# Attention and expert blocks on one core: the row maxima six chunks later, one unit kind paired, work moved off VectorE

**Trace summary.** How to read it: one execution, slowest core, us unless ns; L and a number is a source line. 1 busy time by engine, 2 the same in 40 slices (tenths; PEclk the granted TensorE clock), 3 DMA queues, 4 the chain that set the end, 5 groups by cost and what they waited for, 6 DMA issues and landing times.

```text
span 926.1 us, 27217 instructions
## 1 busy us (share of the span) xinstructions
PE 780.1 (84%) x8012; PEld 430.1 (46%) x8012; DVE 715.9 (77%) x1794; ACT 634.8 (69%) x1350; POOL 552.0 (60%) x829
## 2 busy tenths in 40 slices
PE   1378788888878788799999999999999999998973
PEld 0123343343434344455555555655655655554552
DVE  3187999998878789688888888788788788797531
ACT  1216778787767677677877877877877877877740
POOL 4655667676644334356666666666666657655454
PEclk9999999999989999899999999999999999999996
DMA  6943342433433345556656656756656657654210
GB/s 189 318 127 109 115 128 91 138 94 114 125 95 117 116 138 154 175 169 179 197 176 185 206 162 189 208 159 193 200 157 200 197 151 205 191 159 139 87 56 6
DMA packets 189942, 141.55 MB, mean 153 GB/s; under 512 B 9508, under 2 KB 178596, under 8 KB 189876
## 3 DMA queue, kind: packets, MB, share of 16 engines
q1 hardware_dynamic: 187604, 139.43, 50.0%
q10 hardware_dynamic: 2272, 1.31, 0.5%
HBM read 99.50 MB, written 40.42 MB: 151 GB/s over the span
## 4 chain that ended last, share of the span: by engine, by line
POOL 34%; issue 26%; PE 19%; DVE 13%; POOLq 3%; DMA 2%; ACT 2%; SPq 0%; DVEq 0%; ACTq 0%
DVE nmax L824 6%; PE ps_c L925 5%; PE ps_t L951 4%; POOL parts L547 4%; POOL rem L546 4%; POOL z L594 2%; POOL z L593 2%; PE ps_m L1040 2%; POOL resid L613 2%; POOL h2t L587 2%; POOL h2t L588 2%; PE ps_f L1055 2%; POOL rstd_r L540 2%; PE ps_s L955 1%; POOL z L602 1%
## 5 line engine op out<-in xcount | busy, mean ns | idle before, releaser
L824 DVE TENSOR_REDUCE nmax<-ps_s 128x2 f32<-128x512 f32 x768 | 504.7, 681 | 86.5 <-PE ps_s L955 84.3
L651 ACT ACTIVATE prob<-ps_t 128x512 f32<-128x512 f32 x768 | 429.8, 600 | 119.7 <-PE ps_t L951 113.1
L951 PE MATMUL ps_t<-qst,kst 64*128 64x256 bf16 x1536 | 267.2, 276 | 61.9 <-DVE nmax L824 56.4
L955 PE MATMUL ps_s<-kst,qst 64*128 64x256 bf16 x1536 | 274.6, 282 | 9.3 <-DVE nmax L824 5.3
L925 PE MATMUL ps_c<-prob,vx 128*32 128x256 f32 x3072 | 210.3, 392 | 0.0
L951 PEld LDWEIGHTS ps_t<-qst,kst 64*128 64x128 bf16 x1536 | 97.4, 94 | 237.6 <-DVE nmax L824 110.9
L925 PEld LDWEIGHTS ps_c<-prob,vx 128*32 128x32 f32 x3072 | 83.0, 110 | 68.4 <-issue 31.7
L955 PEld LDWEIGHTS ps_s<-kst,qst 64*128 64x128 bf16 x1536 | 96.6, 95 | 24.2 <-DVE nmax L824 14.1
L546 POOL TENSOR_TENSOR rem<-qk,parts 128x512 f32<-128x512 f32 x48 | 55.8, 1162 | 51.9 <-ACT parts L708 51.9
L1055 PE MATMUL ps_f<-y1T,wp 128*128 128x256 f32 x256 | 73.1, 410 | 5.9 <-ACT hid L685 4.6
L533 POOL TENSOR_TENSOR veps_f<-mv_f,epsc 128x2 f32<-128x2 f32 x32 | 6.2, 195 | 114.6 <-DVE mv_f L763 114.6
(11 more groups left out here) (129 smaller groups left out, 1150.9 us busy)
## 6 DMA issues: line engine op xcount, KB each, us to landing
qst<-qk_s SPq DMA_DIRECT2D x48, 512.0 KB, 3.9
kst<-qk_s SPq DMA_DIRECT2D x48, 512.0 KB, 5.1
wp<-wp_d SPq DMA_DIRECT2D x32, 579.0 KB, 4.2
qk_s<-parts SPq DMA_DIRECT2D x96, 192.0 KB, 2.0
qk_s<-parts SPq DMA_DIRECT2D x96, 128.0 KB, 2.0
rows<-row_d SPq DMA_DIRECT2D x32, 384.0 KB, 4.7
wq<-wq_d SPq DMA_DIRECT2D x32, 193.0 KB, 3.0
mod<-mod_s SPq DMA_DIRECT2D x16, 384.0 KB, 7.3
```

Of the source, the lines that this page charges most:

```text
L651: a.activation(prob[:, c % 8], ps_t[c % 2][:], ACT.Exp, scale=SCALE).then_inc(s_exp, 1)
L824: ve.tensor_reduce(nmax[:, (m if c >= LAG else m + 1) % 2, :, j], ps_s[c % 2][:].rearrange("p (t k) -> p t k", t=NT), AX.X, ALU.max, negat ...
L951: scored = te.matmul(ps_t[c % 2][:, t * S:(t + 1) * S], kst[m][rows_o, r, t * P:(t + 1) * P], qst[m][rows_o, r], start=True, stop=True)
L955: last = te.matmul(ps_s[c % 2][:, t * S:(t + 1) * S], qst[i][rows_o, r, t * P:(t + 1) * P], kst[i][rows_o, r], start=True, stop=True)
```

**Timings so far.**

| what | value |
|---|---|
| device time, median of three | 928.3 us |
| the profiled execution: its time, its span | 927.94 us, 926.1 us |
| TensorE matmuls busy | 780.1 us (84%) |
| VectorE busy | 715.9 us (77%) |
| ScalarE busy | 634.8 us (69%) |
| GpSimd busy | 552.0 us (60%) |
| granted TensorE clock, mean | 0.978 |
| chain that ended last, by engine | GpSimd 34%, issue 26%, TensorE 19%, VectorE 13% |
| nmax, 768 reductions | 504.7 us, 681 ns each |
| prob, 768 exponentials | 429.8 us, 600 ns each |
| the two stores of the maxima's lanes, issued by ScalarE, 96 issues | 622 ns each |
| loads of qst and kst, 512 KB each, issue to landing | 3.9 and 5.1 us |
| loads of mod, 384 KB each, issue to landing | 7.3 us |

**Reference program.**

```python
x = L0_attn_hidden_states                      # (16, 256, 128)
mod = (_silu(L0_c) @ L0_wmod).reshape(L0_c.shape[0], 6, 1, -1)
sa, ca, ga, sb, cb, gb = (mod[:, 0], mod[:, 1], mod[:, 2], mod[:, 3], mod[:, 4], mod[:, 5])
ga = (2 * (ga >= 0) - 1) * jnp.maximum(jnp.abs(ga), 0.25)
gb = (2 * (gb >= 0) - 1) * jnp.maximum(jnp.abs(gb), 0.25)
h = _layernorm(x, axis=-1) * (1 + ca) + sa
x = x + ga * _L0_attn_ref(h, ...)
h = _layernorm(x, axis=-1) * (1 + cb) + sb
x = x + gb * _L0_ffn_ref(h, ...)

# _L0_attn_ref(x)
xn = (x - mu) / jnp.sqrt(var + EPS) * ln_gamma + ln_beta
qkv = jnp.einsum('bsh,oh->bso', xn, W_qkv) + b_qkv
scores = jnp.einsum('bhqd,bhkd->bhqk', q, k) / jnp.sqrt(jnp.asarray(HD, x.dtype))
probs = jax.nn.softmax(scores, axis=-1)
ctx = jnp.einsum('bhqk,bhkd->bhqd', probs, v)
return x + jnp.einsum('bsh,oh->bso', ctx, W_out) + b_out

# _L0_ffn_ref(x): each expert layer attends, adds, normalises, and runs 128 -> 512 -> 128 with relu
gate_logits = x.mean(axis=1) @ gate_w.T + gate_b
_, top_idx = jax.lax.top_k(gate_logits, K)     # K = 2 of E = 4
...
return jnp.einsum('be,ebsd->bsd', gate_weights * mask, expert_outs)
```

**Patch.** The lag of the maxima goes from 3 chunks to 9, so that the last maxima of a unit are taken in chunk 8 of the step ahead of its scores instead of chunk 2. The transposed maxima leave the bank ps_m for the free half of ps_p, and SyncE instead of ScalarE issues the two transfers of the maxima's lanes, behind the stack loads of the same step. GpSimd splits queries and keys one step later, at the head of its step and not at its end. In steps of kind a the chunks are now paired as in kind f, the gate of the residual is multiplied into the output weights by GpSimd (woga) instead of into the product by VectorE, and the token sums come from ScalarE's copy instead of a reduction of VectorE. The rows of mod are loaded one for each step instead of all at the start, and most slots of both tables move.

```diff
--- before.py
+++ after.py
...
-LAG = 3
+LAG = 9
...
-    "v": 0, "last quad": 1, "context back": 2, "max turn": 5, "context turn": 7, "h turn": 8, "q, k": 11,
-    "out": 13, "x turn": 14,
-    "x norm": 0, "context": 1, "max row": 4, "max lanes": 7, "h out": 7, "context out": 11, "q out": 11,
-    "k out": 12, "x out": 14,
-    "vx": 1, "divide": 3, "h sums": 4, "h norm": 6, "norm": 7, "x sums": 12, "residual": 13, "sums": 15,
-    "sums join": 15, "token sums": 15,
+    "last quad": 0, "context back": 5, "v": 7, "context turn": 7, "h turn": 9, "max turn": 10, "q, k": 10,
+    "out": 13, "x turn": 15,
+    "x norm": 0, "context": 3, "context out": 7, "h out": 9, "max row": 11, "q out": 11, "k out": 13,
+    "x out": 15,
+    "norm": 1, "h sums": 4, "divide": 5, "vx": 7, "h norm": 8, "x sums": 12, "residual": 13, "sums": 14,
+    "sums join": 15,
...
-    "last quad": 1, "v": 2, "context back": 2, "x turn": 4, "max turn": 6, "hidden 0": 6, "context turn": 7,
-    "q, k": 10, "hidden 1": 10, "out": 15, "ffn 0": 15, "ffn 1": 15,
-    "context": 1, "x out": 4, "max row": 7, "context out": 7, "max lanes": 9, "relu 0": 9, "q out": 11,
-    "k out": 13, "relu 1": 13,
-    "last residual": 0, "norm": 3, "vx": 5, "divide": 5, "last join": 6, "last norm": 9, "residual": 15,
+    "last quad": 1, "v": 1, "context back": 2, "x turn": 3, "hidden 0": 7, "q, k": 7, "context turn": 8,
+    "hidden 1": 10, "max turn": 11, "out": 15, "ffn 0": 15, "ffn 1": 15,
+    "context": 1, "x out": 3, "q out": 7, "relu 0": 9, "context out": 9, "max row": 11, "relu 1": 13,
+    "k out": 15,
+    "last residual": 0, "norm": 1, "last join": 4, "vx": 5, "divide": 6, "last norm": 7, "residual": 15,
...
+        self.mods = kind(6) == 'a' and (phase is not None or 0 <= u + 6)
...
+        woga = sb("woga", [P, 2, D])
...
-        mT = ps_m[0:2 * NH, 0:S // 2].bitcast(BF16)
+        mT = ps_p[0:2 * NH, S:S + S // 2].bitcast(BF16)
...
-            for i, (lo, hi) in enumerate(MOD_ROWS):
-                for b in range(lo, hi):
-                    sp.dma_start(mod[:, b].rearrange("p r d -> p (r d)"),
-                                 mod_s[b:b + 1, :].broadcast_to([P, 6 * D])).then_inc(s_mod[i], 16)
-                if i == 1:
-                    sp.dma_start(x[:, 4:B], xv[:, 4:B]).then_inc(s_x[1], 16)
+            def load_mod(b):
+                ge(sp, s_mod, 16 * b)
+                sp.dma_start(mod[:, bass.ds(b, 1)].rearrange("p b r d -> p (b r d)"),
+                             mod_s[bass.ds(b, 1), :].broadcast_to([P, 6 * D])).then_inc(s_mod, 16)
+            load_mod(0)
+            sp.dma_start(x[:, 4:B], xv[:, 4:B]).then_inc(s_x[1], 16)
...
+                if f.maxrow:
+                    sp.wait_ge(s_mrow, u + 2)
+                    for o in range(2):
+                        sp.dma_start(qst[(m + 1) % RING][P // 2 * o + SLOTS:P // 2 * o + LANES],
+                                     mrow[2 * PAIRS * o:2 * PAIRS * (o + 1)]).then_inc(s_mld, 16)
+                if f.mods:
+                    load_mod(u + 6)
...
-                    pool.wait_ge(s_qk, p + 1)
-                    first, second, third = (parts[:, m % 2, :, i] for i in range(PARTS))
+                    pool.wait_ge(s_qk, u + 4)
+                    first, second, third = (parts[:, (m + 3) % 2, :, i] for i in range(PARTS))
...
+                first_steps = isinstance(u, int) and u < 0
+                if f.stack and first_steps:
+                    split()
...
-                    if isinstance(u, int):
-                        for i, (lo, hi) in enumerate(MOD_ROWS):
-                            if p == lo:
-                                pool.wait_ge(s_mod[i], 16 * (hi - lo))
+                    pool.wait_ge(s_mod, 16 * (p + 1))
+                    alone(pool)
...
+                if f.stack and not first_steps:
+                    split()
+                if f.prep == 'a':
...
-                if f.tail == 'f':
-                    rsqrt("f", u - 2 - UA)
...
-                if f.ffn == 'a':
-                    pool.wait_ge(s_xh2, z + 1)
-                    ge(pool, s_xTe, z)
-                    alone(pool)
-                    ch.link(g.tensor_tensor(h2t[:], xh2[:], modrow(f.fb, CB), ALU.mult))
-                    alone(pool)
-                    g.tensor_tensor(h2t[:], h2t[:], modrow(f.fb, SB), ALU.add).then_inc(s_h2, 1)
+                if f.tail == 'f':
+                    rsqrt("f", u - 2 - UA)
...
+                if f.scores == 'a':
+                    ge(pool, s_op, u - 1)
+                    alone(pool)
+                    g.tensor_tensor(woga[:, m % 2], aw[:, 3 * D:4 * D], mod[:, bass.ds(u, 1), GA, :].rearrange("p b d -> p (b d)"),
+                                    ALU.mult).then_inc(s_woga, 1)
+                if f.prep == 'a':
+                    ch.link(g.tensor_tensor(z1[:], h[:], bc(arow[:, 1]), ALU.add))
+                    ch.link(g.tensor_tensor(z1[:], z1[:], modrow(f.pb, GA), ALU.mult))
+                    alone(pool)
+                    g.tensor_tensor(at(x, f.pb), z1[:], at(x, f.pb), ALU.add).then_inc(s_z, 1)
+                if f.ffn == 'a':
+                    pool.wait_ge(s_xh2, z + 1)
+                    ge(pool, s_xTe, z)
+                    alone(pool)
+                    ch.link(g.tensor_tensor(h2t[:], xh2[:], modrow(f.fb, CB), ALU.mult))
+                    alone(pool)
+                    g.tensor_tensor(h2t[:], h2t[:], modrow(f.fb, SB), ALU.add).then_inc(s_h2, 1)
+                if f.ahead == 'a':
+                    rsqrt("x", p + 2)
...
-                if f.prep == 'a':
-                    ch.link(g.tensor_tensor(z1[:], h[:], bc(arow[:, 1]), ALU.add))
-                    ch.link(g.tensor_tensor(z1[:], z1[:], modrow(f.pb, GA), ALU.mult))
-                    alone(pool)
-                    g.tensor_tensor(at(x, f.pb), z1[:], at(x, f.pb), ALU.add).then_inc(s_z, 1)
-                if f.ahead == 'a':
-                    rsqrt("x", p + 2)
-                if f.prep:
-                    split()
...
-                    if due(f.maxrow, "max lanes", c):
-                        act.wait_ge(s_mrow, q + 1)
-                        for o in range(2):
-                            act.dma_start(qst[(m + 1) % RING][P // 2 * o + SLOTS:P // 2 * o + LANES],
-                                          mrow[2 * PAIRS * o:2 * PAIRS * (o + 1)]).then_inc(s_mld, 16)
...
-                        a.activation(h2T[:, bass.ds(f.fb, 1)].rearrange("p b s -> p (b s)"), ps_f[:, 0:S], ACT.Copy).then_inc(s_xTe, 1)
+                        a.activation(h2T[:, bass.ds(f.fb, 1)].rearrange("p b s -> p (b s)"), ps_f[:, 0:S], ACT.Copy,
+                                     accum_out=hsum[:, bass.ds(f.fb, 1)]).then_inc(s_xTe, 1)
...
-                        x2_done = ch.mark(ve.tensor_tensor(x2[:], pv, mod[:, bass.ds(f.wb, 1), GA, :].broadcast_to([P, NT, D]), ALU.mult))
+                        x_done = ch.mark(ve.tensor_tensor(at(x, f.wb), pv, at(x, f.wb), ALU.add))
...
-                    if f.post == 'a' and due(f.post, "residual", c):
-                        ch.after(x2_done)
-                        x_done = ch.mark(ve.tensor_tensor(at(x, f.wb), x2[:], at(x, f.wb), ALU.add))
...
-                    if due(f.ffn, "token sums", c):
-                        dve.wait_ge(s_xTe, z + 1)
-                        ve.tensor_reduce(hsum[:, bass.ds(f.fb, 1)], ps_f[:, 0:S], AX.X, ALU.add).then_inc(s_hsum, 1)
...
-                paired = f.scores == 'f'
+                paired = f.scores is not None
...
-                        ge(pe, s_vx, f.nqk)
+                        ge(pe, s_cnTe, w + 1)
...
-                            ge(pe, s_hsum, z)
+                            ge(pe, s_xTe, z)
...
+                        ge(pe, s_mrow, f.nmrow)
...
-                            wo = aw[:, 3 * D:4 * D]
+                            pe.wait_ge(s_woga, w + 1)
+                            wo = woga[:, (m + 1) % 2]
...
-                        ge(pe, s_mrow, f.nmrow)
...
-                            ge(pe, s_mrow, f.nmrow)
...
-                pe.wait_ge(s_hsum, (n + 1) * GG)
+                pe.wait_ge(s_xTe, (n + 1) * GG)
...
```

More of the change, by code:

```diff
@@ L59 @@
 SA, CA, GA, SB, CB, GB = range(6)
-LAG = 3
-MOD_ROWS = (0, 1), (1, 4), (4, B)
+LAG = 9
 GG = B // 2
@@ L330, in program @@
         s_modst = sem("s_modst")
-        s_mod = [sem(f"s_mod{i}") for i in range(len(MOD_ROWS))]
+        s_mod = sem("s_mod")
         s_const = sem("s_const")
@@ L368, in program @@
         s_cnTe = sem("s_cnTe")
+        s_woga = sem("s_woga")
         s_op = sem("s_op")
@@ L374, in program @@
         s_xTe = sem("s_xTe")
-        s_hsum = sem("s_hsum")
         s_yres = sem("s_yres")
@@ L1077 @@
 POOL_A, POOL_F = 44, 38
-DVE_A, DVE_F = 28, 20
+DVE_A, DVE_F = 24, 20
 def kernel(**inputs):
```

**After the run.** The kernel now needs 7.8% more time.

The kernel after took 1001.54 us (median of four runs, 999.37 to 1003.43) beside 928.54 us for the kernel before on the same chip. The ratio is 1.078, with a 95% interval of 1.076 to 1.081: it is 73 us slower. Its profiled execution took 1003.43 us, with a span of 1001.6 us.

A forecast was written before the change was run, and what follows sets the result against it. VectorE was taken to bound kind a and TensorE kind f. From 928.3 us, 12 (VectorE's relief), 8 (TensorE's gaps) and 2 (start) come off, giving 906; with 4 us kept for collisions, 910 us, range 893 to 931.

The forecast's parts named there:

- what was kept for collisions: Whole kernel: 4 us held back from the summed gain for new collisions at the moved slots, making 906 into 910 us.
- counter-case: Maxima's lanes behind 1 MB of stack loads: 0.5 us late in 48 steps, 24 us lost, near 935 us; chance of slower 0.18.
- VectorE's relief, 12 us: Kind a: one pass over x and the token sums leave VectorE, 0.8 us for each of 15 steps, 12 us.
- The sum for the residual in time, 8 us: Kind f: split at the step's head fills GpSimd's idle time, resid in time; a third of TensorE's gaps, 8 us.
- ScalarE free of two issues: Kind f: ScalarE loses two DMA issues a step; no size of its own given.
- The start, 2 us: Start of the kernel: loading mod one row a step shortens it by perhaps 2 us.

**Why the prediction was wrong.**

The prediction was 910 us, in a range from 893 to 931, and the kernel took 1001.5 us against 928.5.

**The main cause.** Each step's scores need the row maxima as two extra lanes of the query stack, two transfers of 8 KB. The change makes them ready only late in the step, by moving the maxima six chunks, and has SyncE issue them right behind 1 MB of stack loads. They land too late, in the step followed in the trace 6.3 us after ScalarE had copied the maxima, and TensorE stands still at the border of the steps: its matmuls wait 58.0 us in 27 stops, where the kernel before has one stop of 0.3 us. With the lanes' issue put ahead of the stack loads on SyncE, and nothing else changed, the matmuls no longer wait for them and the time falls to 944.2 us, so it is worth 57 of the 73 us.

**The step that failed: what was kept for collisions.** The prediction took 4 us off the gain for "new collisions at the moved slots" and put the late lanes into its strongest counter-case, at 935 us, with a chance of slower of 0.18. The counter-case had the mechanism right and the size wrong. It was sized as 0.5 us late in each of 48 steps, 24 us; measured were 58.0 us in 27 stops, up to 4.0 us each, 2.1 us in the mean. Most of the rows to size it were at hand. In the kernel before, a stack load took 3.9 and 5.1 us from issue to landing; the copy of the maxima moved to chunk 11 of 16; a step of the first kind lasts 17.1 us, so near 5 chunks of 1.07 us, 5.3 us, were left. If the stack loads are issued about when the copy runs, and the lanes land no earlier than they do, the copy and a landing after 5.1 us already fill that time, and two issues of 0.62 us go beyond it. This is an estimate from those rows, and it has no slack.

**SyncE's order or the bytes.** The counter-case named the same queue. Both parts count, but the bytes in flight cost on another queue too. With ScalarE issuing the lanes on its own queue the matmuls still waited 30.0 us for them, and in one step the landing came 5.7 us after the copy. With the stack loads also held until the lanes had landed, the matmuls waited no more, the landing came at most 2.8 us after the copy, and the time fell from 998.4 to 973.7 us. And with the split put back to the end of GpSimd's step the lanes stood behind the stack loads on SyncE as in the changed kernel, but were issued 2.4 us after them, and the matmuls waited only 2.3 us; that kernel took 1034.7 us for another loop of waits. The Trainium skill, DMA: Bandwidth & Descriptors, section Queues, rings and completion order, says that the queues of SyncE and ScalarE are rings on the same 16 engines, among which each engine takes turns packet by packet; the trace agrees so far that a second queue bought no fast landing, 4.96 us from the second issue there against 3.66 us on SyncE's.

**VectorE's relief, 12 us.** The prediction read 82.13 of 88 us busy as a bound and took 0.8 us off each of 15 steps of kind a. Made alone on the kernel before, the relief gave a ratio of 1.001 (1.000 to 1.003). VectorE was busy 8 us less and waited longer instead, from 120 to 296 us first of all for TensorE's scores (11.2 us and not 7.3) and for the context (4.1 and not 1.2). So it was wrong to take the busy share for a bound. The waits fit a loop through both score tiles, where VectorE and TensorE wait in turn for each other and two operations off the loop are not in it, but what bounds a step there is argued and not shown: the relief also puts a multiplication on GpSimd, over which 34% of the chain that ended last runs in the kernel before (13% over VectorE), and no run takes that apart. With the lanes first, the stretch up to the first gate is 4.1 us shorter than before, so lag, slots or pairing may give a little there; no run tells them apart.

**The sum for the residual in time, 8 us.** Of kind f the prediction held that the split at the head of GpSimd's step fills its idle time, so that resid, the sum that GpSimd prepares for VectorE's residual, is not late. The second half came true: of VectorE's 17.0 us of waits for it between 400 and 800 us none is left. The first did not: GpSimd idled 85.0 us there for the variance of one norm, and now idles 83.6 us for that of the other (78.4 us with the lanes first). And no time came of it. With the lanes first TensorE's matmuls wait only 4.2 us for the maxima between 500 and 800 us, where they waited 15.4, and the stretch from the second gate to the end is still 12.5 us longer than before. New waits stand in their place, such as 9.2 us of TensorE for VectorE's norm in these 300 us. So the gaps at the maxima shrank by far more than the third that was counted on, and the gain was lost elsewhere.

**ScalarE free of two issues.** The prediction named it without a price. Between the kernel that has ScalarE issue the lanes with the stack loads held (973.7 us) and the one with SyncE issuing them first (944.2 us) lie 29.5 us, so it is worth something with these slots; the two differ also in the order of the stack loads, and the share of each isn't told apart. It goes with this that the kernel with the lanes on ScalarE's queue and the stack loads not held took 998.4 us, 70 us over the kernel before, with 30.0 us of the matmuls' wait for the lanes.

**The start, 2 us.** It was an estimate without a row, and no stretch isolates it.

**The lower clock.** The granted clock fell from 0.978 to 0.904 in the profiled execution. It is not the main cause: with nothing but the lanes' order changed it was 0.959 again, and of the executions of the changed kernel one at 0.906 took 1001.05 us and one at 0.937 took 1002.04 us. With the lanes first it was 1.00 from 20 to 60 us, and with the norm of kind f moved as well it was 0.50 there, the lower of its two levels (2.4 and 1.2 GHz); the first gate came at 255.9 and at 255.5 us. The clock of that stretch cost nothing that can be seen. What the 0.93 to 0.98 of kind f cost in the changed kernel was not isolated. It hardly explains the last 16 us: with the norm moved it was 1.00 from 500 to 800 us, and that kernel took 949.05 us.

**What to carry to other kernels.**

When a small transfer on the path of the next step is moved later, add up its whole way in the new place: ready time, the issuer's program order, and a landing time beside whatever large transfers are issued in the same microseconds, on any queue. Issue the small urgent transfer first, or keep the large one back until it has landed. And a busy share above 90% does not make an engine the bound of a loop of engines that wait for each other in turn; take the work off alone and look whether its idle time grows by as much.

**What the runs showed of the hardware.**

- Of two transfers of 8 KB the second took at most 2.2 us from its issue to landing with the 1 MB of stack loads held back, 3.66 us right behind them on the same queue, and 4.96 us beside them on another queue, in one step of each kernel.
- VectorE's norm (tensor_scalar, both operands in SBUF) took 339 ns a half in the kernel before and 943 ns in the mean while GpSimd ran its split; the cast of the maxima, beside other work of GpSimd, grew from 186 to 590 ns. The maxima from PSUM stayed at 679 to 682 ns, and the batch sums from SBUF at 280 ns. With its slot moved away from the split the norm took 387 ns. The Trainium skill, GPSIMD Engine Reference, section Specifications, says that GpSimd shares its SBUF interfaces with VectorE, and that VectorE's instructions in a 2-port mode or with two SBUF inputs contend; the norm's two times agree with it, and in which mode the norm ran the trace does not show.
- Faster by 560 ns in each half, the norm bought nothing in the slot tried, where TensorE waited longer for it (16.6 us against 9.2 in 300 us).
